# Moving the last group's read scaling from GpSimd to ScalarE, with an earlier difference signal and an earlier copy of the third pair's keys

### Which function is being tuned?

```python
s = s * alpha[..., None]
u = jnp.einsum('bhd,bhdv->bhv', kt, s)
s = s - beta[..., None] * jnp.einsum('bhd,bhv->bhdv', kt, u)
s = s + beta[..., None] * jnp.einsum('bhd,bhv->bhdv', kt, vt)
out = jnp.einsum('bhdv,bhd->bhv', s, qt)
...
y = y * jax.lax.rsqrt(jnp.mean(y * y, axis=-1, keepdims=True) + EPS) * w_hn
y = y.reshape(B, T, H * DV)
y = x + y @ w_out * gate
```

### What does the change do?

GpSimd no longer multiplies the last group's read by its scale; ScalarE does it, in eight instructions of one head each, after the second pair's squares. The semaphore of the differences counts twice for each pair: once after the first difference (`dleaf`) and once after the last (`dend`). ScalarE's first factor waits for the first count, the others for the second. For the third pair (p = 2) ScalarE copies keys and queries ahead of the factors rather than behind them.

```diff
-    d_ready, e_ready, dleaf_read = sig("d_ready", HP), ...
+    d_ready, e_ready, dleaf_read = sig("d_ready", 2 * HP), ...
...
-            i.then_inc(d_ready.sem, 1)
+                if dst is dleaf or dst is dend:
+                    i.then_inc(d_ready.sem, 1)
...
+            if g == NG - 1:
+                return
             pool.wait_ge(yr_ready.sem, yr_ready.at(c, g + 1))
             pool.tensor_tensor(ysb[:, g % 2, :, :], ysb[:, g % 2, :, :],
                                yr[:, :].unsqueeze(2).broadcast_to([P, H, DV]), ALU.mult).then_inc(yn_ready.sem, 1)
...
-                pool.wait_ge(d_ready.sem, d_ready.at(nxt, 2))
+                pool.wait_ge(d_ready.sem, d_ready.at(nxt, 4))
...
+        def scale_last_read(c):
+
+            g = NG - 1
+            act.wait_ge(yr_ready.sem, yr_ready.at(c, g + 1))
+            for h in range(H):
+                y = ysb[:, g % 2, h, :]
+                m = act.activation(y, y, ACT.Copy, scale=yr[:, h:h + 1])
+            m.then_inc(yn_ready.sem, 1)
...
             if 0 in parts:
-                act.wait_ge(d_ready.sem, d_ready.at(c, p + 1))
+                act.wait_ge(d_ready.sem, d_ready.at(c, 2 * p + 1))
                 act.activation(eleaf[:, s, :], dleaf[:, s, :], ACT.Exp, scale=-1.0).then_inc(dleaf_read.sem, 1)
             if 1 in parts:
+                act.wait_ge(d_ready.sem, d_ready.at(c, 2 * p + 2))
                 act.activation(g3, g3, ACT.Exp, scale=-1.0)
...
             squares(c, 1)
+            if last:
+                scale_last_read(last)
             for p in range(2, HP):
+                if p == 2:
+                    keys(c, p)
                 factors(c, p)
                 ends_turned(c, p - 2)
                 if nxt:
                     (square_x, rsqrt_x)[p - 2](nxt)
                 if last:
                     turned(last, NG - 4 + p, 3 - p)
-                keys(c, p)
+                if p > 2:
+                    keys(c, p)
                 squares(c, p)
...
             read_rstd(c, NG - 1)
+            scale_last_read(c)
             for q in range(2):
                 turned(c, NG - 1, q)
```

More of the change, by code:

```diff
@@ L565, in attention @@
     l_ready, g_ready, hv_ready = sig("l_ready", 1), sig("g_ready", 1), sig("hv_ready", 1)
-    d_ready, e_ready, dleaf_read = sig("d_ready", HP), sig("e_ready", HP), sig("dleaf_read", HP)
+    d_ready, e_ready, dleaf_read = sig("d_ready", 2 * HP), sig("e_ready", HP), sig("dleaf_read", HP)
     e2_ready = sig("second_leaf_factor_ready", HP)
```

### What did one profiled run look like?

The page is one execution under the profiler, slowest core; times in us unless marked ns, Lnnn a source line. Parts: engine busy times, 40 slices in busy tenths (PEclk is TensorE's granted clock), DMA queues, the critical chain, the costliest instruction groups (busy, mean ns, idle before and its releaser), DMA issues. The chain is left out here.

```text
span 1523.9 us, 43440 instructions
## 1 busy us (share of the span) xinstructions
PE 1208.4 (79%) x17832; PEld 765.9 (50%) x17832; DVE 1174.8 (77%) x3084; ACT 710.5 (47%) x1549; POOL 361.2 (24%) x321
## 2 busy tenths in 40 slices
PE   3366697879888889789888978797879887865895
PEld 0133274437553665266435744474437553642794
DVE  3667869996989798978897889878996978304674
ACT  4163145633564356425653465245633544332673
POOL 1040017000720063004400370018000710121243
PEclk9978888989899998999899989998999989877898
DMA  8997000101000100110110001000101010122334
GB/s 224 298 301 194 21 9 9 37 1 30 23 23 14 30 23 10 28 26 6 30 29 23 9 22 37 21 10 23 36 5 33 16 25 5 30 67 87 82 95 147
DMA packets 129029, 81.66 MB, mean 54 GB/s; under 512 B 75201, under 2 KB 119553, under 8 KB 128834
## 3 DMA queue, kind: packets, MB, share of 16 engines
q1 hardware_dynamic: 125378, 69.94, 17.5%
q0 software_dynamic: 3456, 8.95, 1.9%
HBM read 27.72 MB, written 51.15 MB: 52 GB/s over the span
## 5 line engine op out<-in xcount | busy, mean ns | idle before, releaser
L751 POOL TENSOR_TENSOR yr<-yr,inv 128x8 f32<-128x8 f32 x32 | 9.8, 308 | 626.4 <-ACT yr L918 626.2
L1795 DVE SCALAR_TENSOR_TENSOR state<-state,gam,ps 128x128 f32<-128x128 f32 x448 | 119.7, 340 | 24.0 <-PE ps L1310 24.0
L1746 DVE TENSOR_TENSOR nv<-kq,kq_blk 128x31 f32<-128x31 f32 (+15 forms) x248 | 114.9, 463 | 7.8 <-DVE kend L346 0.5
L1426 PE MATMUL ps<-wv,ident 128*128 128x512 f32 x192 | 112.4, 686 | 0.3 <-DVEq L1757 0.3
L1752 DVE TENSOR_TENSOR kq<-kq,nv 128x31 f32<-128x31 f32 (+15 forms) x248 | 89.7, 362 | 3.3
L1348 PE MATMUL ps<-yt,wout 128*128 128x128 f32 x512 | 79.4, 319 | 7.8 <-ACT yt L900 7.8
L1055 ACT ACTIVATE ysb<-ps 128x512 f32<-128x512 f32 x64 | 38.1, 595 | 100.5 <-PE ps L1289 100.5
L237 PE MATMUL ps<-eleaf,wf 128*128 128x512 f32 x112 | 63.2, 693 | 25.9 <-DVEq L1757 16.0
L1183 PE MATMUL ps<-r,headind 128*16 128x512 f32 x64 | 45.6, 804 | 47.1 <-ACT w L894 26.3
L1326 PE MATMUL ps<-wv,hv 128*128 128x512 f32 x128 | 73.1, 656 | 11.8 <-DVEq L1757 11.8
L1348 PEld LDWEIGHTS ps<-yt,wout 128*128 128x128 f32 x512 | 73.1, 228 | 12.3 <-ACT yt L900 8.8
(11 more groups left out here) (317 smaller groups left out, 3195.1 us busy)
## 6 DMA issues: line engine op xcount, KB each, us to landing
slot_d<-row SPq DMA_DIRECT2D x16, 2064.0 KB, 22.1
xin<-slot_d SPq DMA_DIRECT2D x39, 129.0 KB, 2.1
a_d<-yt SPq DMA_DIRECT2D x8, 512.0 KB, 2.6
kq_blk<-a_d SPq DMA_DIRECT2D x32, 128.0 KB, 2.9
u_d<-kq SPq DMA_DIRECT2D x8, 512.0 KB, 2.7
ub<-u_d SPq DMA_DIRECT2D x128, 32.0 KB, 2.0
wall<-in_w SPq DMA_DIRECT2D x8, 512.0 KB, 8.1
xt<-in_xT POOLq DMA_DIRECT2D x8, 256.0 KB, 3.4
```

Of the source, the lines that this page charges most:

```text
L1426: pe.matmul(bw.t[:, :], ident[:, :], wv[:, 0:512], start=True, stop=True)
L1746: dve.tensor_tensor(prod, tu[:, 0:n, j:j + 1].broadcast_to([P, n, m]), na[:, j + 1:CH, j].unsqueeze(1).broadcast_to([P, n, m]), ALU.mult). ...
L1795: k = dve.scalar_tensor_tensor(out=state[:, hp, b, :], in0=state[:, hp, b, :], scalar=gam[:, hp, b:b + 1], in1=banks[j].t[:, DV * x:DV * x ...
```

### How long did it take before?

| what | us |
|---|---|
| median of 3 runs | 1529.16 (1517.85 to 1537.18) |
| the profiled execution, time / span | 1525.65 / 1523.9 |
| TensorE (matmul) busy | 1208.4 (79%) |
| VectorE busy | 1174.8 (77%) |
| ScalarE busy | 710.5 (47%) |
| GpSimd busy | 361.2 (24%) |

### Faster or slower?

Change in run time: +0.77%.

| | before | after |
|---|---|---|
| median of 12 runs, us | 1526.62 (1510.58 to 1537.18) | 1532.72 (1529.98 to 1541.47) |
| ratio | | 1.0077, 95% interval 1.0053 to 1.0102 |
| span of the profiled execution, us | 1523.9 | 1529.3 |
| ScalarE busy, us | 710.5 | 730.2 |
| GpSimd busy, us | 361.2 | 348.3 |

By the ratio the kernel became 0.8% slower. The ratio is taken over the runs counted as fast and is not the quotient of the two medians, which is 1.0040 (6.1 us).

The account below looks back on a forecast made before the run. VectorE was taken as nearly full in each chunk's product stage, then held by TensorE's transposes of kend. Seven chunks at 0.9 us (+6) and the first (-2) gave +4 us: 1533 us, range 1511 to 1545.

Parts of the forecast that it names:

- The sum of 4 us: Whole kernel: +6 us from seven chunks with a preceding one, perhaps -2 us from the first, +4 us together.
- Closing VectorE's gap for the keys: VectorE, product stage, before the third pair: the 3.33 us gap closes but mostly opens a wait ahead of kend.
- The delay of yt: ScalarE's copy to yt, behind the third pair's factors, slips from 425.78 to about 427.5, a delay of 1.7 us.
- Seven chunks at 0.9 us: Product stages of the seven chunks with a preceding one: each ends about 0.9 us later, +6 us in all.
- The first chunk: Product stage of the first chunk, with no projection to hold back: perhaps -2 us.
- The scaling and the early signal: Scaling off GpSimd: differences end about 2.8 us earlier, near 418.6; ScalarE's eight scalings cost about 2 us of idle time.
- the slack at that engine's next wait: VectorE's kend product at 433.20 needs TensorE's transposes, due about 432.4: slack 0.8 us against a delay of 1.7.

### Why was the prediction right?

The prediction was 1533 us with 1511 to 1545 as its range; 1532.72 was measured, against 1526.62 before. The mechanism was right: the gap closes, and its price comes back ahead of `kend`. That the time came within 0.3 us is luck. It was 4 us added to 1529.16, the median of the three runs of the kernel before that were known; the median of all twelve is 1526.62, so the medians differ by 6.1 us. The sum of 4 us also holds one step that failed and one that was too even.

**The main cause.** ScalarE runs its list in order, and the change puts two copies, and the wait for TensorE's third keys, ahead of the third pair's eight factor instructions. Everything behind the factors slips, among it the copy to `yt` that TensorE's projection needs. TensorE's list is in order too: the transposes of `kend` stand behind the projection and some squares, and VectorE needs them. In the kernel before with only this order changed, the time rose to 1.0119 of before (interval 1.0092 to 1.0145). With the whole change but the old order it fell to 0.9909 (0.9884 to 0.9933). With the whole change, the new order included, and only the copy to `yt` moved ahead of the keys and factors, it was 0.9932 (0.9915 to 0.9948). So the order costs more than the rest of the change brings, and the late copy to `yt` carries most of the cost.

**Closing VectorE's gap for the keys.** The prediction said that the 3.33 us gap would close and mostly reappear ahead of kend. In the chunk that was examined, the third, it fell to 0.15 us, and the wait ahead of kend became 3.81 us. In the other seven chunks a gap of 0.54 to 1.35 us remained there, now a wait for the first factor. VectorE's total wait for kend's transposes went from 4.6 to 29.1 us.

**The delay of yt.** ScalarE's copy to `yt` was to come 1.7 us later. In the third chunk, counted from GpSimd's first difference for the chunk (388.79 before, 385.33 after), the copy started at 36.99 us before and 38.25 after: 1.3 us. TensorE had reached the keys 0.4 us sooner, counted in the same way. The transposes of kend nevertheless ended 1.8 us later, counted in the same way (432.37 and 430.69), in part because the projection ran longer: 3.76 us, from 424.31 to 428.07, instead of 3.46. The net price in this chunk was 57.4 to 58.4, or 1.0 us; 0.9 was predicted.

**Seven chunks at 0.9 us.** This was too even. The seven chunks with a preceding one lost 1.3, 1.0, 1.4, 0.0, 0.5, 0.3 and 0.1 us, 4.7 in all where 6 was predicted. In a late chunk of the kernel before, the projection already took 3.75 us and VectorE already waited 0.63 us for kend, so that chunk was nearly as slow as it became.

**The first chunk.** This step failed. It was to gain about 2 us because there is no projection to hold back. It lost 2.1 (51.7 to 53.8). The squares of the third pair also stand behind the factors on ScalarE and ahead of the transposes of kend on TensorE. In the first chunk of the kernel before, TensorE did not wait for them; in the kernel after it waited 3.6 us, and VectorE then 2.54 us for kend:

```profile
109.14 1.89 PE L1202 MATMUL ps<-r,headind 128*16 128x512 f32 x2 [3.60 <-ACT r L897]
...
113.83 0.69 DVE L1674 TENSOR_TENSOR kend<-kq,dend 128x512 f32<-128x512 f32 x1 [2.54 <-PE ps L1377]
```

The size of this loss is uncertain. The kernel with the `yt` copy moved ahead has the same order in the first chunk, where there is no `yt` to copy: TensorE waited 3.8 us for the squares there, and the stage took 52.1 us, a loss of 0.4. With only the order of the kernel before changed it took 54.3. The two misses offset each other only in part: the stages lost 6.7 us (4.68 + 2.06), where +4 was predicted.

**The scaling and the early signal.** GpSimd's differences were to be complete 2.8 us earlier, and they were (ScalarE's 6.91 us wait for them vanished), and ScalarE's eight scalings took 2.44 us in idle time, near the 2 us predicted. The kernel after could not use it: the differences were complete 4.14 us before ScalarE reached the factors. With the keys put behind the factors again, the same two parts gave 0.9909 of the time before. How that gain divides between scaling and signal was not tried.

**What stays open.** The stages explain 6.7 us. The medians differ by about as much (6.1 us), but the ratio of 1.0077 answers to 11.8 us on 1526.62. For the order alone the stages lose 7.4 us against the profiled execution of the kernel before, where its medians differ by 16.5 us and its ratio answers to 18 us on 1515.79. Single executions of the kernel before spread from 1510.58 to 1537.18, and the profiled one took 1525.65. Outside the product stages it took 7.4 us longer than the order-alone kernel did, for both spans are 1523.9 us. Most of that, 6.4 us, lies in one stretch, from the end of the first chunk's stage to the second chunk's first difference: 105.1 us before, 99.2 after, 98.8 with the order alone, 94.8 with the old order restored. No run shows why.

### What carries over to other kernels?

When an instruction is moved ahead in the list of an engine that works it in order, look at what else stands behind it and who waits for that: here two copies moved ahead made a copy for another engine late. Closing a gap on the engine that fills a stage can bring no more than the slack at that engine's next wait (0.8 us here, against a gap of 3.33). Before moving an instruction ahead, compare when its input is ready with when the work it overtakes could start: in the kernel after, the first of the two copies could start 2.9 us after the differences were complete (417.99 against 415.14), so the old order was the better one once the differences came early.

### What did the runs show of the hardware?

The wait for `yt` also slows the projection behind it. Stretches of the traces, one row each (us, then busy time and count of PE, PEld, DVE, ACT and POOL, then TensorE's granted clock, DMA share and GB/s). The kernel after, TensorE idle and then its projection:

```profile
421.00:424.00 3.00, 0.00 (x0) 0.00 (x0) 3.00 (x4) 3.00 (x8) 1.28 (x1) 0.61 0.00 0
424.30:428.00 3.70, 3.69 (x17) 3.48 (x17) 2.62 (x4) 0.84 (x2) 0.00 (x0) 0.50 0.00 0
```

The projection with the keys put back behind the factors, where TensorE had not waited for it:

```profile
413.30:415.40 2.10, 2.10 (x23) 1.97 (x18) 2.10 (x2) 0.93 (x2) 0.82 (x1) 1.00 0.00 0
```

The kernel before, its projection in the timeline and then the stretch that holds it:

```profile
426.50 3.46 PE L1348 MATMUL ps<-yt,wout 128*128 128x128 f32 x16 [1.52 <-ACT yt L900]
```

```profile
426.50:430.00 3.50, 3.50 (x17) 3.38 (x18) 2.63 (x4) 1.81 (x4) 0.04 (x1) 0.57 0.00 0
```

The same 16 matmuls took 2.05 us at a granted clock of 1.00 and 3.8 us at 0.50. Those are the two levels, 2.4 and 1.2 GHz. The projection of the kernel before, behind a wait of 1.5 us, ran at a mean of 0.57 and took 3.46 us. So removing the wait for `yt` pays about 1.4 us again in the projection itself, which is part of why the kernel with the whole change but the old order gains 23.4 us in its stages (453.4 to 430.0).

The Trainium skill says on its page "TensorE: Matmul & The Clock Gate", Part 1, "the default state is throttled, and activity releases the throttle". The traces agree: 1.00 where TensorE had not stood waiting for `yt`, 0.50 after it had stood idle for 3.9 us.

Instructions of VectorE and GpSimd took longer side by side. In the kernel before, a 128x512 product on VectorE took 2.38 us beside GpSimd's 2.76 us scaling, and 0.69 us with GpSimd idle:

```profile
412.13 2.38 DVE L1625 TENSOR_TENSOR km<-kq,dleaf 128x512 f32<-128x512 f32 x1
...
428.51 0.69 DVE L1625 TENSOR_TENSOR km<-kq,dleaf 128x512 f32<-128x512 f32 x1
```

The same scaling took 1.90 us in another place of the chunk. The Trainium skill's page "SBUF — State Buffer", section "SBUF: two separate sides", says that the two engines share one pair of ports; when a VectorE instruction with two inputs in SBUF meets a GpSimd one that reads SBUF, the one that starts first holds the pair for its whole instruction and the other is blocked. The trace agrees: the scaling ran from 411.20 to 413.96, and the product beside it ended 0.55 us later, at 414.51. No run here isolates it.
